# Graph network with feed-forward layers: the first stage in parts, the blocks of pass 2 from totals, and the order by source in three column ranges

### What is the reference?

```python
N, E, H, G = 6250, 100000, 256, 50                       # nodes, edges, width, edge features
def gnn0(h, src, dst, edge_weight, edge_attr, ...):      # pass 1 of the kernel
    h1 = h @ aw_W + aw_b
    C = 0.5 * (cos(edge_weight * (pi / 10)) + 1.0)
    Wf = ssp(ssp(edge_attr @ m1_W + m1_b) @ m2_W + m2_b) * C[:, None]
    agg = segment_sum(h1[src] * Wf, dst, N)
    return ssp(agg @ o1_W + o1_b) @ o2_W + o2_b
def gnn1(x, W, src, dst):                                # pass 2; loops are added to src and dst
    deg_rsqrt = rsqrt(segment_sum(ones, src, N))
    h = x @ W.T
    return segment_sum((deg_rsqrt[src] * deg_rsqrt[dst])[:, None] * h[dst], src, N)
x = x + gnn0(layernorm(x), ...)
x = x + ffn0(layernorm(x), ...)      # the upper half of the tokens by a gate
x = x + gnn1(layernorm(x), ...)
x = x + ffn1(layernorm(x), ...)      # two of eight experts, then a layer norm
```

### Which lines change?

x is loaded in three parts (15, 20 and 15 tiles) and its statistics are taken part by part, the second and third between node tiles. The edges are loaded in two pieces each. The first and last destination of each supertile come straight from the input. Counts and schedule by destination are worked out only where the destinations are not in order. ScalarE clears XT and takes ten of its counts of sources ahead of the node tiles. The blocks of pass 2 are worked out from the totals of the sources, ahead of its node tiles. The order by source takes columns 0 to 83 in turns 0 to 4 of pass 1 (ten blocks a turn), 84 to 293 in turns 5 to 14 (five) and the other 506 in turns 15 to 39 (two); before, it took 259 in turns 0 to 9 and 541 in turns 10 to 34. The scatters of pass 1 begin at turn 6 instead of 11.

```diff
+BURST = 10
+CHUNKS = ((0, 15), (15, 35), (35, 50))
+SPLIT = 112
+EARLY_COUNTS = 10
-    FIRST_TURNS, ORDER_TURNS = TILES // 5, TILES // 5 + TILES // 2
+    FIRST_TURNS = TILES // BURST
+    MIDDLE_TURNS = FIRST_TURNS + TILES // 5
+    ORDER_TURNS = MIDDLE_TURNS + TILES // 2
     MOVE_FROM, MOVE_TO = FIRST_TURNS + 1, (NT - LSET) // LSET
     MOVED = MOVE_TO - MOVE_FROM
     HEAD = EARLY * (MOVED + 1)
+    FRONT = EARLY * (MIDDLE_TURNS + 2 - MOVE_FROM + 1)
...
-            eng.dma_start(X[:, 0:FULL, :], x[0:FULL * P, :].rearrange("(t p) f -> p t f", p=P)).then_inc(s_x, 16)
+            load_x(0)
+            whole = dst[0:(NT - 1) * SUP].rearrange("(e t s) -> e t s", e=1, s=SUP)
+            eng.dma_start(ends[:, 0, 0:NT - 1], whole[:, :, 0]).then_inc(s_win, 16)
+            eng.dma_start(ends[:, 1, 0:NT - 1], whole[:, :, SUP - 1]).then_inc(s_win, 16)
...
+            for k in range(1, len(CHUNKS)):
+                load_x(k)
...
-            load_ends(rec_d, 1)
-            phase_end(eng, 0)
+            eng.wait_ge(s_wfirst, 1)
+            phase_end(eng, 0, stay=False)
...
-            eng.wait_ge(s_order, 2)
-            load_ends(rec_s, 0)
+            eng.wait_ge(s_order, 3)
             phase_end(eng, 5)
...
-            eng.memset(XT[:, :, :], 0.0).then_inc(s_zero, 1)          # GpSimd
+            for k in range(2):                                        # ScalarE
+                eng.activation(XT[:, k, :].rearrange("p (a n) -> p a n", n=TILES),
+                               zero50[:, :].unsqueeze(1).to_broadcast([P, P, TILES]), ACT.Copy)
...
+            for b in range(EARLY_COUNTS):
+                if b > 1:
+                    eng.wait_ge(s_cos, b)
+                count_one(b, (scanc, maskc)[b % 2])
+            root(1, slice(*CHUNKS[0]))
+            transposed(p1, lambda t, a: xT[:, a, :, :], "mm",
+                       fills=((0, 2, count_src, lambda: root(2, slice(*CHUNKS[1]))),
+                              (2, 7, count_src, lambda: root(3, slice(*CHUNKS[2]))),
+                              (7, (TILES - EARLY_COUNTS) // NSET, count_src, None)))
...
+            def statistics_of(k):
+                lo, hi = CHUNKS[k]
+                eng.wait_ge(s_x[k], 16 if k < len(CHUNKS) - 1 else 32)
+                for t in range(lo, hi):
+                    measure(t, tile_of_x(t), s_stat)
+                statistics(1, slice(lo, hi), k)
...
-            node_tiles(p1, s_h[0], finish1, fills=((0, TILES // 5, count_dst, None),))
+            statistics_of(0)
+            node_tiles(p1, s_h[0], finish1, fills=((0, 2, None, lambda: statistics_of(1)),
+                                                   (2, 7, None, lambda: statistics_of(2))))
...
             def order_first(j, u):
+                done = u * len(number) + 1
+                for part, pair in ((2, j - 2), (1, j - 1), (0, j)):
+                    for n in range(2 if 0 <= pair < BURST // 2 else 0):
+                        b, k = u * BURST + (pair * 2 + n), pair % 3 * 2 + n
+                        if part == 0:
...
+                            eng.tensor_scalar(mask6[k], src_hi[:, first], iota_f[0:ROWS, bass.ds(b, 1)], None,
+                                              ALU.is_equal).then_inc(s_fill, 1)
+                        if part == 1:
...
+                            eng.tensor_tensor_scan(scan6[k], mask6[k], tmpc[:, first], off0[0:ROWS, bass.ds(b, 1)],
+                                                   ALU.add, ALU.add).then_inc(s_fill, 1)
+                        if part == 2:
...
+                            eng.copy_predicated(rankc[:, first], mask6_i[k], scan6[k]).then_inc(s_fill, 1)
+                            eng.tensor_copy(off0[0:ROWS, bass.ds(b, 1)], scan6[k][:, FRONT - 1:FRONT]).then_inc(s_fill, 1)
...
-            schedule(1, 2)
+            schedule(chain, 1, 2)
+            def blocks_of_supertiles():
+                chain(eng.tensor_tensor_scan(s50[:, 6, :], tot[:, 1, :], zero50[:, :], 0.0, ALU.add, ALU.add))
...
+                chain(eng.tensor_scalar(to_q, to_q, c1[:, 2:3], None, ALU.is_ge))
+                chain(eng.tensor_scalar(from_q, iota_f[:, 0:NT], float(SUP), None, ALU.mult))
+                chain(eng.tensor_scalar(from_q, from_q, c1[:, 2:3], None, ALU.is_ge))
+                eng.sem_inc(s_mq, 1)
+                eng.wait_ge(s_sched, 3)
...
             node_tiles(p2, None, finish2)
-            windows(1)
```

More of the change, by code:

```diff
@@ L115, in gnn_ffn_kernel @@
     HEAD = EARLY * (MOVED + 1)
-    assert ORDER_TURNS <= MOVE_TO and 3 * HEAD <= COLS
+    FRONT = EARLY * (MIDDLE_TURNS + 2 - MOVE_FROM + 1)
+    assert ORDER_TURNS <= MOVE_TO and 2 * (HEAD - FRONT) <= COLS and 6 * FRONT <= COLS and 2 * BURST == 4 * (LSET - 3)
     half_of = lambda h: 4 if h == 0 else EARLY - 4
@@ L154, in gnn_ffn_kernel @@
         pos_all = R[:, 10592:10592 + COLS].bitcast(I32)
-        mask2 = [col(4400 + k * HEAD, n=HEAD) for k in range(2)]
-        mask2_i = [col(4400 + k * HEAD, I32, n=HEAD) for k in range(2)]
-        scan2 = [col(5200 + k * HEAD, n=HEAD) for k in range(2)]
+        mask6 = [col(4400 + k * FRONT, n=FRONT) for k in range(6)]
+        mask6_i = [col(4400 + k * FRONT, I32, n=FRONT) for k in range(6)]
+        scan6 = [col(5200 + k * FRONT, n=FRONT) for k in range(6)]
+        mask2 = [col(4400 + k * (HEAD - FRONT), n=HEAD - FRONT) for k in range(2)]
+        mask2_i = [col(4400 + k * (HEAD - FRONT), I32, n=HEAD - FRONT) for k in range(2)]
+        scan2 = [col(5200 + k * (HEAD - FRONT), n=HEAD - FRONT) for k in range(2)]
         src_lo, src_hi = col(11392), col(12192, BF16, COLS // 2)
@@ L257, in gnn_ffn_kernel @@
         s_edges = sem("s_edges")
-        s_big = sem("s_big")
-        s_x = sem("s_x")
+        s_x = [sem(f"s_part{k}") for k in range(len(CHUNKS))]
         s_w = sem("s_w")
@@ L279, in gnn_ffn_kernel @@
         s_win, s_wfirst, s_wcast = (sem("s_" + n) for n in ("win", "wfirst", "wcast"))
-        s_narrow = [sem(f"s_narrow{k}") for k in range(2)]
+        s_narrow = sem("s_narrow")
         s_rec2 = [sem(f"s_rec2{k}") for k in range(LSET)]
@@ L303, in gnn_ffn_kernel @@
         f2 = {n: sem("f2_" + n) for n in ("L1", "act", "L2", "y")}
[L304 removed]
+        s_ctrd, s_topk, s_ctp, s_dvu, s_dvu2, s_dl, s_jk = (sem("s_" + n) for n in ("degree", "topk", "topp", "dvu", "dvu2", "dl", "jk"))
         s_tmp, s_x1, s_y2, s_zz, s_z = (sem("s_" + n) for n in ("tmp", "x1", "y2", "zz", "z"))
@@ L352, in steps @@
                 loop(done, begin, None)
-                if before and begin:
+                if before and begin and not done:
                     before()
@@ L382, in _, with load_x @@
         def _(eng):
-            eng.wait_ge(s_big, 1)
             two = lambda a: a.rearrange("(p c) -> p c", c=COLS)
[L385 to L390, removed]
-            eng.dma_start(X[:, 0:FULL, :], x[0:FULL * P, :].rearrange("(t p) f -> p t f", p=P)).then_inc(s_x, 16)
-            eng.wait_ge(s_zero, 2)
-            eng.dma_start(X[0:TAIL, FULL, :], x[FULL * P:N, :]).then_inc(s_x, 16)
-            eng.wait_ge(s_zero, 5)
+            for v, a in ((dst_i, dst), (src_i, src), (ew, edge_weight)):
+                for part in (slice(0, SPLIT), slice(SPLIT, ROWS)):
+                    eng.dma_start(v[part, :], two(a)[part, :]).then_inc(s_edges, 16)
+            eng.wait_ge(s_zero, 1)
+            eng.dma_start(nxt_i[0:ROWS - 1, 0:1], two(dst)[1:ROWS, 0:1]).then_inc(s_edges, 16)
+            def load_x(k):
+                lo, hi = CHUNKS[k][0], min(CHUNKS[k][1], FULL)
+                eng.dma_start(X[:, lo:hi, :], x[lo * P:hi * P, :].rearrange("(t p) f -> p t f", p=P)).then_inc(s_x[k], 16)
+            load_x(0)
+            whole = dst[0:(NT - 1) * SUP].rearrange("(e t s) -> e t s", e=1, s=SUP)
+            point = lambda a: a.rearrange("(e n) -> e n", e=1)
+            eng.dma_start(ends[:, 0, 0:NT - 1], whole[:, :, 0]).then_inc(s_win, 16)
+            eng.dma_start(ends[:, 1, 0:NT - 1], whole[:, :, SUP - 1]).then_inc(s_win, 16)
+            eng.dma_start(ends[:, 0, NT - 1:NT], point(dst[(NT - 1) * SUP:(NT - 1) * SUP + 1])).then_inc(s_win, 16)
+            eng.dma_start(ends[:, 1, NT - 1:NT], point(dst[E - 1:E])).then_inc(s_win, 16)
+            for k in range(1, len(CHUNKS)):
+                load_x(k)
+            eng.wait_ge(s_zero, 3)
+            eng.dma_start(X[0:TAIL, FULL, :], x[FULL * P:N, :]).then_inc(s_x[-1], 16)
+            eng.wait_ge(s_zero, 6)
             eng.dma_start(attr_s[E:E + SUP, :].rearrange("(p g) f -> p (g f)", g=GRP), attr[:, 0, :]).then_inc(s_sent, 16)
@@ L524, in _, with rearrange_edges, scatter_dst @@
             eng.iota(pos_all, [[1, COLS]], base=SUP, channel_multiplier=COLS).then_inc(s_const, 1)
-            eng.memset(XT[:, :, :], 0.0).then_inc(s_zero, 1)
             eng.memset(attrT[:, :, :], 1.0).then_inc(s_const, 1)
[L529 to L532, removed]
-                eng.wait_ge(s_dstpos, 1)
+            eng.wait_ge(s_const, 10)
```

(223 more changed lines are left out.)

104 lines of the change are left out of this document (39 added, 65 removed).

### Where does the old version spend its time?

The page is one execution under the profiler, slowest core; times in us unless marked ns, Lnnn a source line. Parts: engine busy times, 40 slices in busy tenths (PEclk is TensorE's granted clock), DMA queues, the critical chain, the costliest instruction groups (busy, mean ns, idle before and its releaser), DMA issues. The chain is left out here.

```text
span 3885.9 us, 77527 instructions
## 1 busy us (share of the span) xinstructions
PE 3291.4 (85%) x18554; PEld 2791.8 (72%) x18554; DVE 2506.2 (64%) x6608; ACT 1569.3 (40%) x3665; POOL 2400.8 (62%) x2437
## 2 busy tenths in 40 slices
PE   2599999999999999986699982777777777748997
PEld 1399999999999999974588861555555555527886
DVE  7789988888888777777422241566666666662345
ACT  2566666666666666645588841000000000012332
POOL 1055567777777777667777776777777777750000
PEclk9899999999999999996799986999999999978999
DMA  4133333333333333301000011333333333300000
GB/s 121 54 87 84 83 85 83 85 82 86 85 84 85 87 84 84 86 23 27 2 1 1 1 45 28 103 105 104 105 105 105 104 105 105 104 24 25 19 19 28
DMA packets 329243, 265.47 MB, mean 68 GB/s; under 512 B 247988, under 2 KB 277745, under 8 KB 329061
## 3 DMA queue, kind: packets, MB, share of 16 engines
q0 software_dynamic: 100816, 207.58, 19.0%
q1 hardware_dynamic: 222974, 52.96, 6.8%
q10 hardware_dynamic: 5396, 4.32, 0.4%
HBM read 242.08 MB, written 21.99 MB: 68 GB/s over the span
## 5 line engine op out<-in xcount | busy, mean ns | idle before, releaser
L572 POOL DMA_INDIRECT W<-h,erec x1564 | 1521.8, 973 | 772.1 <-issue 374.6
L1044 PE MATMUL bank<-W 128*128 128x256 f32 x3128 | 780.5, 393 | 219.6 <-DMA W<-h,erec 215.9
L1044 PEld LDWEIGHTS bank<-W 128*128 128x128 f32 x3128 | 565.1, 190 | 435.9 <-issue 353.1
L918 PE MATMUL bank<-m_sb,W 128*128 128x256 f32 x3128 | 739.0, 379 | 0.0
L577 POOL DMA_INDIRECT rec_s<-R x541 | 555.8, 1027 | 164.9 <-issue 164.9
L918 PEld LDWEIGHTS bank<-m_sb,W 128*128 128x128 f32 x3128 | 594.3, 190 | 77.3
L1561 DVE SCALAR_TENSOR_TENSOR X<-bank,rs,X 128x256 f32 x782 | 342.3, 479 | 364.9 <-PE bank L1044 364.0
L661 ACT ACTIVATE st<-st (+3 forms) x11 | 2.4, 222 | 1120.6 <-DVEq L1177 1120.5
L705 ACT ACTIVATE W<-bank 128x512 f32<-128x512 f32 x391 | 233.5, 597 | 526.4 <-PE bank L918 514.3
L929 PEld LDWEIGHTS bank<-W 128*128 128x128 f32 x3128 | 410.5, 191 | 21.6 <-DVE W L1330 1.5
L1302 DVE SCALAR_TENSOR_TENSOR W<-W,bank 128x512 f32<-128x512 f32 x391 | 266.6, 682 | 237.6 <-ACT W L708 231.9
(11 more groups left out here) (282 smaller groups left out, 3957.2 us busy)
## 6 DMA issues: line engine op xcount, KB each, us to landing
W<-h,erec POOLq DMA_INDIRECT x1564
attr<-in_edge_attr SPq DMA_DIRECT2D x390, 50.0 KB, 1.8
h<-W SPq DMA_DIRECT2D x100, 128.0 KB, 1.7
rec_s<-R POOLq DMA_INDIRECT x541
erec<-rec_d SPq DMA_DIRECT2D x391, 3.0 KB
erec<-rec_s SPq DMA_DIRECT2D x391, 3.0 KB, 1.7
X<-in_x SPq DMA_DIRECT2D x1, 6144.0 KB
out_x<-W SPq DMA_DIRECT2D x24, 256.0 KB, 2.1
```

Source lines behind the costliest of these rows:

```text
L572: eng.indirect_dma_start(out=Gt[:, a % GSET, g, :], out_offset=None, in_=table[:, :], in_offset=where).then_inc(s_out[a % GSET], 16)
L918: ins = eng.matmul(bank[4 + b][:, g * H:(g + 1) * H], S1[:, b, k, g * P:(g + 1) * P], m2_sb[:, k, :], start=False, stop=(k == 1 and g == G ...
L1044: ins = eng.matmul(bank[b][:, j * H:(j + 1) * H], hot, Gt[:, a % GSET, g, :], start=(g == 0), stop=(g == GRP - 1))
```

### How fast was the old version?

| what | value |
|---|---|
| median of 3 runs (lowest to highest) | 3884.19 us (3882.82 to 3885.22) |
| profiled execution, its span | 3887.96 us, 3885.9 us |
| busy share of the span: PE, DVE, ACT, POOL | 85%, 64%, 40%, 62% |
| 71 to 160 us: busy PE, DVE, ACT | 64.46, 78.82, 63.07 us of 89 |
| 265 to 350 us (pass 1): busy PE, DVE, POOL | 85.00, 79.14, 44.90 us of 85 |
| scatters after pass 1 (POOL L577 rec_s<-R) | 541, 555.8 us busy and 164.9 us idle ahead of them |
| node tiles of the first stage, last result | 168.29 us |

### What was expected?

Pass 1 was taken as bound by TensorE, with gains in the first stage and the scatter wait before pass 2. Sum: 3884 - 45 - 58 + 5, about 3786 us, between 3764 and 3815 in 8 of 10 cases.

### Did it help?

The kernel now needs 2.8% less time.

The changed kernel takes 3774.01 us (median of 4 runs, 3772.12 to 3775.46) against 3883.53 us: 0.9717 of the time before, 95% interval 0.9700 to 0.9734. The profiled spans are 3772.2 and 3885.9 us, 113.7 us apart, since the profiled execution before lies some 4 us above its median.

| stretch | before, us | after, us | difference |
|---|---|---|---|
| start to the first node tile | 71.45 | 40.10 | -31.35 |
| node tiles of the first stage | 96.76 | 84.33 | -12.43 |
| behind them, to the first load of pass 1 | 23.76 | 2.88 | -20.88 |
| pass 1, to GpSimd's first scatter behind it | 1491.97 | 1490.22 | -1.75 |
| scatters, first to last start | 728.34 | 684.56 | -43.78 |

What follows compares the result with a forecast made beforehand.

Steps and rivals of the forecast that it cites:

- The first stage: Path up to the first load of pass 1: that load goes out at about 146 instead of 191.97, 45 us earlier.
- a start at 52: First stage: node tiles begin at an estimated 52 us instead of 71.45, starting on 15 tiles.
- ScalarE's count and copy would pace the tiles: First stage: once tiles begin, ScalarE's count and copy set their pace at about 1.25 us a tile.
- The two pauses for statistics: First stage: two pauses for statistics among the node tiles cost some 20 us, with the tiles ending near 140.
- the step that tiles starting on 15 statistics are a gain: First stage: node tiles start on 15 tiles instead of after all of x and fifty statistics, part of 45 us gained.
- The scatters: Before pass 2: scatters left over fall from 541 to 506, each 1.33 us, so 47 us go.
- take over as the gate: Before pass 2: node work ends near 2363, just before the scatters' 2368, and nearly becomes what pass 2 waits for.
- The chain put in front of that node work: Before pass 2: end loads and arithmetic are replaced by a chain of about 10 us ahead of the node tiles.
- The end loads and their arithmetic: Between last scatter and pass 2's first load: their 13 us leave this place; with the scatters, gain 58 us.
- Pass 1: Bound by TensorE between the two changed stretches; 5 us added because VectorE has little slack.
- The ten blocks of 84 columns: Pass 1, five turns: they take VectorE some 9.3 us a turn against 8.4.
- The fear that VectorE had no slack: Pass 1: VectorE has little slack in the turns with ten blocks, so 5 us are added.

### Why was the prediction right, and where its terms were not?

The main cause: the first load of pass 1 goes out at 127.31 us instead of 191.97, and 506 scatters instead of 541 (and seven more in both kernels) stand between the passes, 684.6 us instead of 728.3. These two, 64.7 and 43.8 us, are 108.4 of the 113.7 us between the profiled spans. With the order by source and the scatters put back as before, the kernel took 39 us more; with the destinations counted beside the node tiles again, 33 us more (both by the ratio to the kernel before).

- **The first stage, forecast 45 us, measured 64.7.** This term was sized too small. The tiles were expected from 52 to 140 us and pass 1 at 146; they ran from 40.1 to 124.4 and pass 1 began at 127.3. The forecast's own terms, a start at 52, 50 tiles at 1.25 us and 20 us of pauses, add up to 134.5 us and not to 140. For the start at 52 it gave no working; in the trace the edges' first comparison moved from 26.32 to 11.64 us, the wait of 7.35 us for x went, and 35 of the 50 statistics went from in front of the first tile. That ScalarE's count and copy would pace the tiles fits the trace: from 74 to 91 us its copies start every 1.21 us, with no idle time between count and copy. But TensorE was nearly as full there (busy for 16.95 of 17 us, ScalarE for 17.00), and where no count was left, the tiles followed each other at about 1.1 us. The largest piece that a run took back alone is the count of destinations, worth 33.6 us.
- **The two pauses for statistics, forecast at some 20 us.** The pauses are there, 9.6 and 7.9 us without a new tile, and behind each TensorE restarts at a granted clock of 0.50, with three results 2.0 us apart. But the step that tiles starting on 15 statistics are a gain was wrong: with all fifty taken at once the tiles start 12.1 us later, take 23.6 us less, and pass 1 begins 11.5 us earlier; that kernel took 0.9688 of the time before instead of 0.9717. x was not what the tiles waited for.
- **The scatters, forecast 47 us, measured 43.8.** The mechanism was right: they end last, and the node work ahead of pass 2 ends at 2297.7 us, 4 to 5 us before the last scatter starts, so it did not take over as the gate, the event that the next stage waits for. The chain put in front of that node work was forecast at 10 us; counted from the first scatter behind pass 1, the node work ends 11.1 us later than before. The scatters left came 1.337 us apart instead of 1.332, which makes the 3 us.
- **The end loads and their arithmetic, forecast to free 13 us, measured 3.7.** This step failed. The end loads (reads of the first and last record of each group of 256 edges) went, but under them had lain GpSimd's drain, the instruction with which it reaches the barrier, and nobody waited for it as long as VectorE came last. After the change the drain lies alone on the path, and it takes 8.7 us in place of 3.4. With GpSimd signalling right after its scatters had landed, without the drain, the gap from the last scatter's start to the first load was 3.04 us, 12.3 us less than the 15.34 before: the 13 us were there, but for the drain.
- **Pass 1, forecast 5 us longer, measured 1.75 us shorter.** The ten blocks of 84 columns cost VectorE more than estimated, 10.4 us a turn instead of 9.3, and TensorE still did not wait: from 150 to 275 us, in those turns, it was busy for 125.00 of 125 us. With the two ranges of before pass 1 took as long, 1490.4 us. The fear that VectorE had no slack was not borne out. The 1.75 us are thus not from the order; their cause stays open (the granted clock in the first 10 us of pass 1 was 0.50 before the change and 0.66 after).

That the total, 3786 us against 3774, came out close is in part luck: the 20 us missing from the first stage and the 7 us too many in pass 1 stand against some 10 us too many that were forecast for the scatters and the end loads.

On the drain the Trainium skill (Perfetto Trace Analysis, "Sequencer-only Instruction (DRAIN, etc)") says that the profiled span of such an instruction starts once its semaphores are satisfied. The trace agrees: SyncE's own drain, which GpSimd's signal after its last scatter lets go, starts at 2304.3 us too and lasts 7 ns, so GpSimd's 8.7 us are no wait for a semaphore.

### What carries over to other kernels?

When a chain goes from in front of a barrier, look at what the other engines do under it: whatever was hidden, here a drain, becomes the gate, and the gain is the distance to the second latest engine, not the length of the chain. Before work is cut in parts so that it can start earlier, see in the timeline whether it waits for the data at all; if the engine reaches it after the data has landed, the parts only add pauses, and here TensorE also restarted behind each pause at half its clock. Where one engine paces a pipeline and has a second duty in it, see whether the branch that is taken uses the result of that duty; here it did not, and taking the count off was worth 33.6 us.

### What was not expected of the hardware?

GpSimd's drain is of very different lengths, and each program repeats its own. At the barrier ahead of pass 2 it took 3.394 us before the change and 3.391 us with the scatters of before; in the changed kernel, with the statistics at once and with the count beside the tiles it took 8.699 us in all three. At the end of pass 1 it is the other way round: 9.97 and 8.55 us where the scatters begin at turn 11, 2.91 us where they begin at turn 6. What sets it stays open; no run varied the number of transfers alone.

The edges came in faster than the bytes say. Four arrays, each almost whole in one piece of 125 or 124 partitions, let VectorE's first comparison start at 26.32 us; three arrays in pieces of 112 and 13 partitions at 11.64 us. The Trainium skill (DMA: Bandwidth & Descriptors, "Why a DMA increments its semaphore by 16 and not by 1") says that a transfer is spread over the largest number of engines up to 16 that divides its slowest dimension on both sides; by that rule we estimate 16 for 112 rows and 5 for 125. The times fit that, but no run here splits the pieces without also dropping the fourth array and cutting the load of x behind them from one transfer of 6144 KB into parts.

Two VectorE instructions took as long as the GpSimd fill beside them. Before the change it built a 128x128 mask while GpSimd cleared XT; after it, ScalarE clears XT, and the next mask falls beside another fill of GpSimd's. Rows before:

```profile
5.37 10.84 POOL L525 MEMSET XT<- 128x12800 f32 x1
5.53 10.75 DVE L1070 TENSOR_SCALAR ident<-iota_f,pidx 128x128 f32<-128x128 f32 x1
16.32 0.29 DVE L1071 TENSOR_SCALAR tri<-iota_f,pidx 128x128 f32<-128x128 f32 x1
```

Rows after:

```profile
4.87 0.29 DVE L1108 TENSOR_SCALAR ident<-iota_f,pidx 128x128 f32<-128x128 f32 x1
5.14 2.09 POOL L544 MEMSET R<- 32x2400 f32 x1
5.20 2.12 DVE L1109 TENSOR_SCALAR tri<-iota_f,pidx 128x128 f32<-128x128 f32 x1
```

The same instruction took 0.29 us or as long as the fill that had begun just before it. Before the change this cost nothing, as VectorE was through at 19.9 us and the edges came at 26.32. With the edges in at 11.64 us it would have counted, so the clear on ScalarE has a share in the earlier start; no run put it back.
